# New written orders for TensorE's streams in the attention groups of a fused attention and expert layer

**Trace summary.** How to read it: one execution, slowest core, us unless ns; L and a number is a source line. 1 busy time by engine, 2 the same in 40 slices (tenths; PEclk the granted TensorE clock), 3 DMA queues, 4 the chain that set the end, 5 groups by cost and what they waited for, 6 DMA issues and landing times. The chain is left out here.

```text
span 1039.8 us, 22117 instructions
## 1 busy us (share of the span) xinstructions
PE 926.0 (89%) x7874; PEld 388.5 (37%) x7874; DVE 863.4 (83%) x1132; ACT 714.7 (69%) x1542; POOL 462.6 (44%) x588
## 2 busy tenths in 40 slices
PE   3888446999999999999999999999999799999978
PEld 1554312232433334344434433344334333333257
DVE  6999789899899977987797787878797599995856
ACT  3556201788788777876787677867887588789922
POOL 4677568565102234253814564262422255345510
PEclk9999655999999999999999999999999899999989
DMA  9767710301100334054314442255514322012113
GB/s 322 267 240 270 244 44 17 96 3 52 53 2 21 94 113 124 26 155 141 110 42 132 122 136 82 62 155 134 123 34 132 87 58 62 22 57 63 47 41 122
DMA packets 82085, 106.65 MB, mean 103 GB/s; under 512 B 10000, under 2 KB 59064, under 8 KB 80952
## 3 DMA queue, kind: packets, MB, share of 16 engines
q1 hardware_dynamic: 74488, 85.83, 26.0%
q0 software_dynamic: 6528, 17.83, 6.7%
q10 hardware_dynamic: 960, 1.57, 0.5%
HBM read 67.37 MB, written 37.50 MB: 101 GB/s over the span
## 5 line engine op out<-in xcount | busy, mean ns | idle before, releaser
L1268 DVE TENSOR_REDUCE blk<-psP 128x2 f32<-128x1024 f32 (+2 forms) x576 | 639.9, 1161 | 103.5 <-PE psP L1422 43.8
L1213 ACT ACTIVATE probs<-psS 128x512 f32<-128x512 f32 (+3 forms) x1280 | 588.5, 541 | 194.0 <-PE psS L1462 174.4
L1462 PE MATMUL psS<-Qs,Ks 50*128 50x512 f16 (+3 forms) x1280 | 322.8, 355 | 12.6 <-ACT probs L1213 9.2
L1422 PE MATMUL psP<-Ks,Qs 48*128 48x512 f16 (+3 forms) x1280 | 284.2, 365 | 34.8 <-DVE blk L1268 21.9
L1517 PE MATMUL psO<-probs,Vs 128*32 128x512 f32 (+3 forms) x2560 | 305.3, 553 | 10.0 <-POOL probs L1107 8.9
L1107 POOL TENSOR_SCALAR_AFFINE_SELECT probs<-probs 128x512 f32<-128x512 f32 x128 | 88.1, 688 | 356.6 <-ACT probs L1213 341.0
L1462 PEld LDWEIGHTS psS<-Qs,Ks 50*128 50x128 f16 x1280 | 92.8, 94 | 241.8 <-ACT probs L1213 149.1
L1422 PEld LDWEIGHTS psP<-Ks,Qs 48*128 48x128 f16 x1280 | 75.5, 95 | 151.4 <-DVE blk L1268 100.7
L1425 PE MATMUL psP<-later,eye 64*128 64x128 bf16 x1024 | 90.3, 223 | 0.0
L1517 PEld LDWEIGHTS psO<-probs,Vs 128*32 128x32 f32 x2560 | 52.4, 109 | 92.1 <-issue 68.8
L1130 POOL DMA_INDIRECT xn<-norm_scratch,ids x72 | 69.4, 963 | 20.7 <-issue 11.4
(11 more groups left out here) (171 smaller groups left out, 744.0 us busy)
## 6 DMA issues: line engine op xcount, KB each, us to landing
xn<-we_scratch SPq DMA_DIRECT2D x72, 256.0 KB
expert_scratch<-xn SPq DMA_DIRECT2D x36, 256.0 KB
v_scratch<-vst SPq DMA_DIRECT2D x8, 1024.0 KB, 4.0
qk_scratch<-part SPq DMA_DIRECT2D x32, 256.0 KB, 4.0
Vs<-v_scratch SPq DMA_DIRECT2D x16, 512.0 KB, 4.3
Qs<-qk_scratch SPq DMA_DIRECT2D x168, 32.0 KB
Ks<-qk_scratch SPq DMA_DIRECT2D x168, 32.0 KB
acc<-x SPq DMA_DIRECT2D x8, 512.0 KB, 9.1
```

What stands on the lines that cost most here:

```text
L1213: nc.scalar.activation(probs[u % NPR][:, h, q0:CH], psS[:, n % SB, q0:CH], ACT.Exp, scale=exp_scale).then_inc(s_read[n % SB], 1)
L1268: nc.vector.tensor_reduce(out, src, AX.X, ALU.max).then_inc(item_ok[slot], 1)
L1422: ins = pe.matmul(psP[:, slot, at:at + w], Qs[r][rows, qt // CT, p, t * P:(t + 1) * P], Ks[r][rows, kc, p, 0:w], start=True, stop=True)
L1462: pe.matmul(psS[:, n % SB, q0:CH], Ks[r][rows, kt // CT, p, kt % CT * P:(kt % CT + 1) * P], Qs[r][rows, c, p, q0:CH], start=True, stop=Tru ...
```

**Starting point.**

- time, median of 3 runs: 1025.36 us (1024.59 to 1027.56)
- profiled execution, span: 1039.8 us, 22117 instructions
- PE busy: 926.0 us (89%), 7874 matmuls
- PE weight loads busy: 388.5 us (37%)
- DVE busy: 863.4 us (83%), 1132
- ACT busy: 714.7 us (69%), 1542
- POOL busy: 462.6 us (44%), 588
- mean granted TensorE clock: 0.954 of full speed

**Task.**

```python
xn = _layernorm(x, axis=-1)
# attention
qkv = X @ Wqkv                       # 16 heads of 16
Q = _rope(Q); K = _rope(K)
scores = jnp.einsum('bhnd,bhmd->bhnm', Q, K) * scale
scores = jnp.where(causal, scores, -jnp.inf)
attn = jax.nn.softmax(scores, axis=-1)
out = jnp.einsum('bhnm,bhmd->bhnd', attn, V)
out = out.transpose(0, 2, 1, 3).reshape(B, N, D) @ Wout + bout
# experts
weights, selected = jax.lax.top_k(jax.nn.softmax(x @ gate_w.T + gate_b), 2)
norm_w = ...                         # null experts masked, the rest scaled to sum 1
expert_out = jnp.einsum('td,edh->teh', x, expert_w) + expert_b[None, :, :]
out = jnp.einsum('te,teh->th', combine_w, expert_out)
# layer
x = x + attention(xn) + experts(xn)
```

**Change tried.** The strings of the kinds plain (and so route), experts and last are replaced by others with the same letters in another order. All engines read their order from them. Operations, buffers, transfers and the semaphores' rules stay as they are.

```diff
--- before.py
+++ after.py
@@ -924,20 +924,20 @@
 
         PE_ORDER = {
             "plain": (
-                    "ss10s01ssmps10ss01ss01ss01ss10spss01s01sps0s11ss0spss10s01pss01sps0s1s0s1ssp01ss01sps10sp1s0s1s0"
-                    "sp10ssspss10s10sspms10ss10ss01ss01ps01ssp1s0ss10psss01p10sss01p0ss1s01spss1s010sspmsss1001pss10s"
-                    "s01sss01sp01sss10ps10sspsosss01ss01sp01sss10ps10ss0p1sss10psss01p01sss01psss01sss10ssps0s1s01sps"
-                    "sposs10p01sss10ps10spss10s1s0sspss01s10spmps10ss01sss01p10pssoso"),
+                    "ss10s01sspms10ss1s0s10s1ss01s0sp10sss01p01ssp01sss10ps10ssp01sss10pss0s10s1sp0ss1ps0s110sspss100"
+                    "ss1ps01ss0sss1ssmps0s10ss1s10ss0s1p0s1sp10sss01ps10s1ss0p01sss01p0s1spsss01s10sspms01ss0s1s01s1s"
+                    "0ps01ss10ssp10sss01ps10ssps01pss01s10ssp0ss1s1p0ss01spss01s10sps10ssoss10s1s0ssps01ss0ss1p0ss1sp"
+                    "1s0sposss01p10sss01p1ss0sps0s1ss10sspms0101ssspss10ss1s0pppssoos"),
             "route": "",
             "experts": (
-                    "10s10xsspm10s1s0ss10ss10s10sspss1s0y01sss01pss10sxsss10ps01sp10ss01sps01sspss10sy10sss01ps01spxs"
-                    "ss01pys10ssxps01sss10ssmpss10y01sss01ps0s1sxssp10s01ssps01ss1s0pss01s10pss01p10sssp01s10sspmss10"
-                    "s10ss01sss10sss10sp10sss10ps10sp1s0sps10ss0ss1pss10syoss10pxsss10p10ssp10ssy01s10sss0sss1sxps01s"
-                    "ss10pss01sps10spy01sssoss01ss01sps0s1sxpss1s0yosss01ps01sxppmss10s01sps0101ppyosss"),
+                    "ss10s0s1xpms01ss01ss0s1xpsss01y10sss01pssxy01ssxsss10pss01y10sss01p0sss1ps10ss01sps0s1sy0ss1s10p"
+                    "1ss0pss01psss10pss1s0s10ssmps01ss01ss01ss01ps10ssp10sss10ps10sp01ss01pxsss01pss10sys1s00s1ssmps0"
+                    "s1s01sps0s1ss10ssp01sss01pss01sp0s1sss01ssp01sss01ps1s0xssp0s1y10sss10pss10ps10sxps10ssys01spss1"
+                    "0sxpss10sopsss01yosss01p01sss01psss10xp01sss01pss01ss01sppm10sssys10ss10s0s1pposso"),
             "last": (
-                    "10s10ssmspss010s1ss10ss01sps01ss01ps10ssps0s11ss0sps10s1sps0s10spss01sss1s0sps01ss0ps1s01ss01ssp"
-                    "ss01ss10ssspss100s1spmssppsssps0s10ss1ss01sspsss1pss01sss0s1s0spssspssps0sss1ss01spssspsssp0s11s"
-                    "0sssspssspssos0s1sp0s1spssspmssspsssssssspsspsspsossspssspssspssssssspsssssspsspppoo"),
+                    "ss10s0s1mssps01s0ss1s10ss0s1p10ss1s0ps01ss10spss011ss0ps01ss10pss01sps1s0ss01sps01ss10sp0ss1p10s"
+                    "ss01pss1ssss0s1s0smspsssppsssps1s01ss0s0s10sspsss1pss1s0s10ss0s1sp0ssspssps1ss10sssspsssps10ssp0"
+                    "ssss11ssp0ssspssosspmssspssspssspsssssssspsspssspossspssspsspsssssssspsssssspsspppoo"),
         }
```

**Forecast.** TensorE was taken as the limit in the eight attention groups, VectorE and ScalarE close behind. Removing the stall and its half clock gave 1025.4 - 7.2 = 1018.2 us, all else zero; predicted 1018 us, between 1010 and 1026.

**After the run.** Change in run time: -0.48%.

| | before | after |
|---|---|---|
| time, median (9 runs each, run together) | 1027.56 us (1024.59 to 1028.64) | 1023.91 us (1020.32 to 1025.13) |
| ratio, 95% interval | | 0.9952 (0.9935 to 0.9970) |
| profiled execution, span | 1039.8 us | 1022.1 us |

The change makes the kernel faster by 0.48%, 4.9 us of the median before by the ratio (the two medians lie 3.7 us apart). The spans of the two profiles differ by 17.7 us, far more. Its totals are therefore no measure of the gain; single waits in it are.

What follows compares the result with a forecast made beforehand.

Steps and rivals of the forecast that it cites:

- the stall: Start of the seventh group: store of y behind 25 loads leaves TensorE idle 4.46 us; the new order takes that away.
- its price: Seventh group's start: 4.5 us of gap plus 2.7 us from half clock behind it, 7.2 us gained in all.
- The cost elsewhere, put at zero: Rest of the new strings: same letters, similar short waits on VectorE and ScalarE; zero, uncertain by some 5 us either way.
- The way to the other side: Four expert groups: starved reductions or TensorE's halved clock cost some 3 us each over the gain, 1030 us; slower 0.10.

**Why the prediction was right about the stall and wrong about the rest.**

(In what follows a group is one of the eight groups of heads, y an expert product that is stored to memory for GpSimd to gather, pv the eight matmuls that multiply a unit's probs with V, and a mask GpSimd's operation on a unit's probs that a pv waits for.)

The main cause of the measured gain: the store of the last y in the sixth group is no longer queued on SyncE behind the 25 loads for the last group. Before, it was issued at 819.16 us of the span, 9.0 us behind the first of the loads, GpSimd waited for it until 823.84, and TensorE stood idle for 4.46 us and then worked at half the clock. With only this item moved ahead of the last two pv, in one group and all else old, the kernel took 1018.19 us against 1025.83 us (ratio 0.9924). With only this item moved back in the new kernel, a gap of 4.36 us returned and the ratio rose from 0.9952 to 1.0068.

**The stall: right; its price: about right.** The prediction put the gap at 4.5 us and the low clock behind it at 2.7 us, 7.2 us in all. The one moved letter gained 7.8 us (5.7 to 10.0 by the interval). In the profiles the sixth and seventh group together became only 3.9 us shorter by it, as TensorE had new waits of 0.99 and 0.80 us near the moved item. A part of the 7.8 us may come from the last group, which took 84.8 us instead of 90.1 us: the profile of before had a collision there (below), that of the kernel with the moved item had none. With the item moved back in the new kernel the two groups took 207.2 us against 198.0 us, 9.2 us. So the stall's price, net of what else the move does, lies between 3.9 and 9.2 us, depending on the order around it. The granted clock was 0.50 and then 0.89 in the 10 us behind the gap, and 1.00 in the same place of the new kernel. The Trainium skill's page "TensorE: Matmul & The Clock Gate" says in "Part 1: The HAM clock gate" that an idle array falls from 2.4 to 1.2 GHz. By that rule, the trace agrees: the eight matmuls of a pv took 1.94 us behind the gap and 1.07 us where the granted clock was 1.00.

**The cost elsewhere, put at zero: wrong.** This is the step that failed. The prediction took the new strings as equal but for the moved item, with 5 us of uncertainty either way, and gave no row of the last group for it. In fact the new string of the last group costs 7.8 us: with the old one put back in that group alone the kernel took 1013.13 us, ratio 0.9876 against 0.9952 (some 3 us either way by the intervals; in the profiles the last group was 12.2 us shorter). Against it stands 4.9 us of gain beyond the moved letter (0.9924 with the item moved alone, 0.9876 with all but the last string new), of which the parts are too small for their intervals. The two missed terms have opposite signs and leave 2.9 us of loss. That the measured 1023.91 us lies in the range of 1010 to 1026 us is owed to this cancelling, which the prediction had no reason to expect: it is luck. Of the 5.7 us by which it is over the forecast of 1018.2 us, 2.2 us are the median of before, which was 1027.56 us over nine runs and not 1025.4 us.

**What the last string does.** VectorE makes its 32 additions of the first expert's rows in the last group, behind its last reduction, back to back, over 13 to 14 us. The new string brings them 3.3 us earlier against ScalarE's third copy of the group's output. A mask on GpSimd that started 4.3 us into them took 9.46 us instead of 0.63 us and ended 0.50 us behind the last addition. TensorE waited 7.62 us for it and had half the clock for the remaining 16 us of the group. With the additions left out, and the new string kept, the masks took 0.63 us, the group 83.4 us instead of 96.7 us, and the ratio was 0.9880. With the additions left out and the old string in the last group the ratio was 0.9855 and the group 83.1 us. So it is the collision that costs most; up to some 2 us of the time may be the order itself, as those two ratios differ by 0.25% with intervals that overlap.

The Trainium skill says in "SBUF — State Buffer", in the section "SBUF: two separate sides", that VectorE and GpSimd share one pair of ports as an exclusive lock, taken for a whole instruction, also where a VectorE instruction with two SBUF inputs meets a GpSimd one that reads SBUF. This is such a pair, and the trace agrees in that the mask is held beside the additions. It differs in the length: one addition took 0.41 us (13.23 us over 32), and the mask was held for 8.8 us more than its 0.63 us, over some 21 of them. A lock for one instruction does not by itself explain that. That the lock is the mechanism was not shown by a run; that the additions are what stretches the mask was.

**Why the trace of before could have warned, and where it misled.** The same collision stood in it, smaller: TensorE waited 4.25 us for a mask that lay beside the additions.

```profile
992.46 1.08 PE L1517 MATMUL psO<-probs,Vs 128*32 128x256 f32 x8 [4.25 <-POOL probs L1107]
```

The prediction did not read the last group. What the profile of before showed in the groups three to five, 112 to 113 us each, was in turn no property of the strings: with the same strings in another kernel they took 108.8 to 109.5 us.

**The way to the other side** that the prediction named, a loss in each of the expert groups, did not occur: with only their string new the kernel took 1013.74 us, ratio 0.9894, and groups three to five took 108.2 to 108.4 us, against 108.8 to 109.5 us with the old string.

**What to carry to other kernels.**

Where several engines walk one written order, read what each of them does at a letter: a harmless place on TensorE was a place behind 25 DMA issues on SyncE. When orders change, look in the trace for the few long waits and follow each through the queue that issues the transfer, and look also for long trains of VectorE work on SBUF that may come to lie over a GpSimd instruction on the path. A gain of 12.7 us (all but the last string) shrank to 4.9 us, in the main by one such meeting; testing the strings one by one shows it at once. And compare a gain with the lengths of the stages in the profiles: a timed gain of one moved item can contain a change in a stage far behind it.

**What the runs showed of the hardware.**

Issuing 12 loads on SyncE took 4.06 to 4.37 us, 0.34 to 0.36 us each, so 24 of them hold a later store for 8.4 us; in the kernel before, the store went out 9.0 us behind the first of the 25.

A mask beside the row of 32 additions either runs while they go on (0.67 to 0.93 us, with the additions stretched from 13.23 to 14.26 us in all where no mask was held) or is held to their end (9.46 us after; 9.45 us with the store's item moved back; both started 4.27 us behind the first addition). It was not only a matter of the moment. The same mask of the old last string started 6.80 us behind the first addition in the profile of before and was held; in the kernel with only the item moved ahead it started 6.81 us behind and took 0.86 us, and in two more kernels with the old last string it started 6.82 us behind and took 0.85 us. The rows of the first two, before first, each its additions and then the mask:

```profile
978.41 13.51 DVE L1368 SCALAR_TENSOR_TENSOR acc<-xn,wsel,acc 128x256 f32<-128x256 f32 x32
```

```profile
985.21 7.78 POOL L1107 TENSOR_SCALAR_AFFINE_SELECT probs<-probs 128x512 f32<-128x512 f32 x2
```

```profile
961.60 14.26 DVE L1370 SCALAR_TENSOR_TENSOR acc<-xn,wsel,acc 128x256 f32<-128x256 f32 x32
```

```profile
968.41 0.86 POOL L1109 TENSOR_SCALAR_AFFINE_SELECT probs<-probs 128x512 f32<-128x512 f32 x1
```

(The row of 7.78 us holds two masks; 7.2 us of it is the first.) What decides between the two stays open.
